# AdaLN mixture-of-experts and FFN kernel: the first 512 tokens loaded in 32x32 blocks and transposed on VectorE

### Which function is being tuned?

```python
def moe(x, cond_8):                  # shared MLP plus the best two of 8 experts, I = 1024
    w, sel = top_k(softmax(cond_8), 2)           # per batch; w normalised
    return mlp(x, shared) + sum(w[e] * mlp(x, expert[sel[e]]))
    # mlp(x) = (gelu_tanh(x @ gate) * (x @ up)) @ down
def ffn(h):                          # one expert per batch, chosen from the last token
    k = argmax(softmax(gelu(h[:, -1] @ Wp1 + bp1) @ Wp2 + bp2))
    r = gelu(h @ W1[k] + b1[k]) @ W2[k] + b2[k]
    return h + 0.3 * (r @ Wo + bo)
out = x + ffn(moe(x, cond_8))
```

### What was edited?

Half 1 of the first batch is no longer loaded in rows and transposed by TensorE. Eight loads of 64 KB, four on each of two queues, place its 32x32 blocks at transposed block positions, in runs of 128 bytes; two VectorE transposes of 128x512 then turn each block within itself, into SBUF. Half 1 is loaded a second time, in rows, much later. The 8 loads stand ahead of others in the queues; the load of `cond_8` moves from ScalarE's queue to GpSimd's. The three idle products go, and `WARM` becomes 6 (twelve matmuls on zeros). A copy of `x01` out of PSUM goes.

```diff
-    WARM = 4
+    WARM = 6
-        x01 = w2_t[:, 0:HALF]
+        x0_raw = f_raw[:, 0:KH * HALF].rearrange("p (k n) -> p k n", k=KH)
+        x01, x11 = (w2_t[:, k * HALF:(k + 1) * HALF] for k in range(KH))
-        def load_x_tile(eng, i):
-            eng.dma_start(xo[:, 0, TH + i, :], x_v[0, :, TH + i, :]).then_inc(x_tile_loaded[i], 16)
+        def load_x_block(eng, k, g):
+            eng.dma_start(x0_raw[g * QB:(g + 1) * QB, k, :].rearrange("j (r i) -> j r i", i=QB),
+                          in_blocks(x[0, HALF:S, :], k, g)).then_inc(xb_loaded[k], 16)
         # SyncE's queue
+            for g in (0, 1):
+                load_x_block(sp, 0, g)
             load_first("g", shared_gate, 0, first_loaded["g"])
-            for i in (0, 2):
-                load_x_tile(sp, i)
+            for g in (0, 1):
+                load_x_block(sp, 1, g)
             load_first("u", shared_up, 0, first_loaded["u"])
             load_x(0, 0)
...
                         if C == CHUNKS:
+                            sp.wait_ge(x_turned, KH)
+                            load_x(0, 1)
         # GpSimd
+            pool.dma_start(logit[:, :, :], cond_8.partition_broadcast(P)).then_inc(cond_loaded, 16)
         # ScalarE
-            sc.dma_start(logit[:, :, :], cond_8.partition_broadcast(P)).then_inc(cond_loaded, 16)
-            for i in (1, 3):
-                load_x_tile(sc, i)
+            for k in range(KH):
+                for g in (2, 3):
+                    load_x_block(sc, k, g)
...
-            sc.wait_ge(x_transposed, 1)
-            sc.activation(xT_hi[0][:, 2, :], acc[:, 1, 0, :], ACT.Copy).then_inc(x_hi_done, 1)
+            sc.wait_ge(x_turned, 1)
+            sc.activation(xT_hi[0][:, 2, :], x01, ACT.Copy).then_inc(x_hi_done, 1)
...
-                    sc.wait_ge(x_split, KH)
-                    sc.activation(x01, acc[:, 1, 0, :], ACT.Copy).then_inc(x01_kept, 1)
         # VectorE
-            ve.wait_ge(x_transposed, KH)
-            ve.tensor_copy(xT_hi[0][:, 3, :], acc[:, 1, 1, :]).then_inc(x11_hi_done, 1)
+            for k, turned in enumerate((x01, x11)):
+                ve.wait_ge(xb_loaded[k], 16 * GROUPS)
+                ve.transpose(turned, x0_raw[:, k, :]).then_inc(x_turned, 1)
+            ve.wait_ge(x_turned, KH)
+            ve.tensor_copy(xT_hi[0][:, 3, :], x11).then_inc(x11_hi_done, 1)
         # TensorE (turn_x now transposes half 0 only, k by k)
             for _ in range(WARM):
                 clear(1, HALF)
-            pe.wait_ge(ident_ready, 1)
-            turn_x(1)
-            idle_product(3)
```

More of the change, by code:

```diff
@@ L223, in adaln_moe_ffn @@
         x_loaded = [sem(f"x_loaded{t}") for t in range(2)]
-        x_tile_loaded = [sem(f"x_tile_loaded{i}") for i in range(TH)]
+        xb_loaded = [sem(f"xb_loaded{k}") for k in range(KH)]
+        x_turned = sem("x_turned")
         first_loaded = {p: sem(f"first_loaded_{p}") for p in ("g", "u")}
@@ L231, in adaln_moe_ffn @@
         x_split = sem("x_split")
-        x01_kept = sem("x01_kept")
         x_summed = sem("x_summed")
@@ L305, in adaln_moe_ffn @@
         inner_act = (act[:, 0, :], act[:, 1, :], h32[:, 0, :], h32[:, 1, :])
-        TILE_ORDER = (1, 0, 3, 2)
         X1_ORDER = ((1, 0), (0, 0), (1, 1), (0, 1))
@@ L640, in _ @@
             for k in range(KH):
-                sc.wait_ge(x_transposed, KH + k + 1)
+                sc.wait_ge(x_transposed, k + 1)
                 sc.activation(xT_hi[0][:, k, :], acc[:, 0, k, :], ACT.Copy).then_inc(x0_hi_done, 1)
@@ L763, in x_lo @@
                         ve.wait_ge(x0_hi_done, k + 1)
-                    ve.tensor_tensor(xT_lo[0][:, 2 * t + k, :], acc[:, t, k, :],
+                    ve.tensor_tensor(xT_lo[0][:, 2 * t + k, :], (x01, x11)[k] if t else acc[:, 0, k, :],
                                      xT_hi[0][:, 2 * t + k, :].bitcast(fp32), ALU.subtract).then_inc(x_split, 1)
@@ L768, in x_sums @@
                 if n == 0:
-                    ve.wait_ge(x01_kept, 1)
-                    ve.wait_ge(x_transposed, 4)
+                    ve.wait_ge(x_turned, KH)
+                    ve.wait_ge(x_transposed, KH)
                     ve.tensor_tensor(x_sum[XT1], x01, acc[:, 0, 0, :], ALU.subtract).then_inc(x_summed, 1)
@@ L773, in x_sums @@
                     ve.wait_ge(x_summed, 1)
-                    ve.tensor_tensor(x_sum[XV2], x_sum[XT1], acc[:, 1, 1, :], ALU.add).then_inc(x_summed, 1)
+                    ve.tensor_tensor(x_sum[XV2], x_sum[XT1], x11, ALU.add).then_inc(x_summed, 1)
                 elif n == 2:
-                    ve.tensor_tensor(x_sum[XV3], x01, acc[:, 1, 1, :], ALU.add).then_inc(x_summed, 1)
+                    ve.tensor_tensor(x_sum[XV3], x01, x11, ALU.add).then_inc(x_summed, 1)
                 else:
@@ L922, in add_moe @@
                     q = 2 * (1 - u) + i
[L923 to L927, removed]
+                    ve.wait_ge(x_loaded[1 - u], 16 * b + 16)
                     ve.wait_ge(c_turned, 4 * b + 2 * u + i + 1)
@@ L1308, in final, with turn_x @@
                         last.then_inc(sum_done, 1)
[L1310 to L1326, removed]
+            def turn_x():
+                pe.wait_ge(ident_ready, 1)
+                pe.wait_ge(x_loaded[0], 16)
+                for k in range(KH):
+                    for i in range(TH):
+                        last = pe.transpose(acc[:, 0, k, i * P:(i + 1) * P],
+                                            xo[:, 0, i, k * P:(k + 1) * P], ident[:, :])
+                    last.then_inc(x_transposed, 1)
             def first_tile():
@@ L1339, in first_tile @@
                             pe.matmul(o, wl, xh, start=False, stop=False, skip_group_check=True)
-                        turn_x(0)
+                        turn_x()
                         for k, (wh, wl, xh, xl) in enumerate(terms):
```

### What does the profiler show before the change?

The page is one execution under the profiler, slowest core; times in us unless marked ns, Lnnn a source line. Parts: engine busy times, 40 slices in busy tenths (PEclk is TensorE's granted clock), DMA queues, the critical chain, the costliest instruction groups (busy, mean ns, idle before and its releaser), DMA issues.

```text
span 430.4 us, 6511 instructions
## 1 busy us (share of the span) xinstructions
PE 425.8 (99%) x2011; PEld 354.1 (82%) x2011; DVE 358.8 (83%) x617; ACT 297.0 (69%) x531; POOL 11.6 (3%) x22
## 2 busy tenths in 40 slices
PE   8999999999999999999999999999999999999997
PEld 5888888888888888887888778888888888889897
DVE  4987889998998999889799888989899984668863
ACT  5566686777878786877778888687787865574350
POOL 2800000000000000000000000000000000000000
PEclk9999999999999999999999999999999999999999
DMA  7522831211120221112012111611211000014102
GB/s 241 169 69 61 174 109 50 74 50 50 49 74 25 56 69 49 50 49 74 26 59 65 47 51 50 153 57 50 73 46 28 3 0 0 2 49 101 61 0 99
DMA packets 43953, 27.57 MB, mean 64 GB/s; under 512 B 19888, under 2 KB 43184, under 8 KB 43920
## 3 DMA queue, kind: packets, MB, share of 16 engines
q1 hardware_dynamic: 42832, 26.10, 21.5%
q0 software_dynamic: 512, 0.66, 0.7%
q10 hardware_dynamic: 576, 0.40, 0.3%
HBM read 25.05 MB, written 2.10 MB: 63 GB/s over the span
## 4 chain that ended last, share of the span: by engine, by line
PE 98%; ACT 1%; issue 0%; DVE 0%; ACTq 0%
PE turn L1129 63%; PE acc L1129 31%; PE acc L1355 1%; PE acc L1272 1%; PE acc L1317 1%; ACT L536 1%; ACT turn L600 0%; PE turn L1338 0%; ACT h_hi L591 0%; ACT xT_hi L636 0%; PE turn L1346 0%; PE turn L1343 0%; PE turn L1347 0%; PE turn L1339 0%; PE turn L1350 0%
## 5 line engine op out<-in xcount | busy, mean ns | idle before, releaser
L1129 PE MATMUL turn<-xT_hi,w_lo 128*128 128x512 f32 (+1 forms) x368 | 140.4, 381 | 0.2 <-ACT turn L600 0.2
L1129 PE MATMUL turn<-xT_lo,w_hi 128*128 128x512 f32 (+1 forms) x368 | 139.8, 380 | 0.0
L1129 PE MATMUL turn<-xT_hi,w_hi 128*128 128x512 f32 (+1 forms) x368 | 139.8, 380 | 0.0
L591 ACT ACTIVATE h_hi<-h 128x512 fp32r<-128x512 f32 x96 | 60.3, 628 | 44.1 <-DVE h L822 44.0
L832 DVE TENSOR_TENSOR h_lo<-h,h_hi 128x512 fp32r<-128x512 f32 x96 | 66.8, 696 | 19.2 <-ACT h_hi L591 17.5
L1129 PEld LDWEIGHTS turn<-xT_hi,w_lo 128*128 128x128 f32 x368 | 69.2, 188 | 14.2 <-ACT turn L600 1.1
L1129 PEld LDWEIGHTS turn<-xT_hi,w_hi 128*128 128x128 f32 x368 | 69.2, 188 | 13.1
L1129 PEld LDWEIGHTS turn<-xT_lo,w_hi 128*128 128x128 f32 x368 | 69.2, 188 | 12.9
L1129 PE MATMUL acc<-h_hi,w_lo 128*128 128x512 f32 x192 | 75.0, 390 | 0.0
L1129 PE MATMUL acc<-h_hi,w_hi 128*128 128x512 f32 x192 | 74.7, 389 | 0.0
L1129 PE MATMUL acc<-h_lo,w_hi 128*128 128x512 f32 x192 | 74.7, 389 | 0.0
(11 more groups left out here) (164 smaller groups left out, 469.7 us busy)
## 6 DMA issues: line engine op xcount, KB each, us to landing
w_raw<-n_L_cond_skill_gate_dram SPq DMA_DIRECT2D x16, 256.0 KB, 3.1
w_raw<-in_L_cond_skill_up_dram SPq DMA_DIRECT2D x16, 256.0 KB, 3.0
w_raw<-n_L_cond_skill_down_dram SPq DMA_DIRECT2D x16, 256.0 KB, 2.8
w_raw<-_L_cond_shared_down_dram SPq DMA_DIRECT2D x8, 256.0 KB, 2.9
w_raw<-_L_cond_shared_gate_dram SPq DMA_DIRECT2D x7, 256.0 KB, 3.1
w_raw<-in_L_cond_shared_up_dram SPq DMA_DIRECT2D x7, 256.0 KB, 2.9
out_dram<-xo SPq DMA_DIRECT2D x7, 256.0 KB, 2.2
xo<-in_x_dram SPq DMA_DIRECT2D x3, 512.0 KB, 5.7
```

The lines of the kernel that those rows point to most:

```text
L591: sc.activation(h_hi[:, m % RING, :], h32[:, m % 2, :], ACT.Copy).then_inc(h_hi_done, 1)
L1129: ins = pe.matmul(o, l, r, start=start and i == 0, stop=stop and i == len(passes) - 1, skip_group_check=True)
```

### What were the times without the change?

| | before |
|---|---|
| median of three runs | 432.47 us |
| profiled execution, own time | 432.24 us |
| its span | 430.4 us |
| TensorE matmul busy | 425.8 us (99%) |
| VectorE busy | 358.8 us (83%) |
| ScalarE busy | 297.0 us (69%) |
| chain that ended last, on TensorE | 98% |

### What happened to the run time?

Change in run time: +0.33%.

The changed kernel takes 433.62 us, the median of 15 runs (432.45 to 436.61), against 432.52 us before (15 runs beside it, 431.66 to 433.47). The medians differ by 1.10 us, 0.25%. The ratio of the two sets of runs, which is not the quotient of the medians, is 1.0033, 95% interval 1.0019 to 1.0047: slower by about 0.3%. The spread is as telling as the median: the runs before lie within 1.8 us, those after within 4.2 us, and the long ones put the means further apart than the medians (433.83 against 432.49 us). The profiled execution after is one of the shortest, 432.45 us with a span of 430.6 us, so its trace shows only part of the loss.

A forecast was written before the change was run, and what follows sets the result against it. TensorE was taken as the bound, with only the start mattering. Tile 0's 0.5 us earlier start is lost waiting for half 0 and the rest moves back 0.5 us: 432.47 + 0.5, about 433.0 us, range 431.6 to 434.4 us.

The forecast's parts named there:

- TensorE bounds the kernel and only the first ten microseconds matter: Whole kernel: 98% of the chain that ended last is TensorE, which hardly pauses once tile 0 has begun at 7.63 us.
- Tile 0 was to start at 7.1 us: Start of the kernel: VectorE transposes replace TensorE's eight, so tile 0 starts near 7.1 us, 0.5 us earlier.
- The transposes: Before tile 0: two VectorE transposes of 0.70 us each, the first over at 6.3 us, ScalarE's rounding 0.6 us later.
- its table load: ScalarE before its rounding: 1.28 us, released by the condition over another queue; may take back part of the earlier start.
- its other branch: If half 0 comes in time, the earlier start stays and the time is about 431.9 us; faster was given 0.14.
- Half 0 was to land near 9.2 us: Inside tile 0: half 0 lands after its transposes' 8.63 us, TensorE waits, the early start is lost, 0.5 us more.
- two more issues ahead of it: DMA queue at the start: two more issues stand before half 0's load, issued at 2.71 us before the change.
- 1.7 us of added DMA work: DMA at the start: half 1's 512 KB cost about 3.3 us in place of 1.6 us, partly in idle DMA time.
- The rate of the short runs: Half 1's loads in runs of 128 bytes: about 157 GB/s at a full share, against about 337 for row loads.
- The sum without the clock: Whole kernel: 432.47 + 0.5, about 433.0 us, no change by the bound of 0.2%; same was given 0.53.
- the strongest way to slower: Tile 0: half 0 lands at 10 us, 1.4 us late, then matmuls at half rate; about 434.5 us; slower 0.33.

### Why was the prediction right or wrong?

The forecast was 433.0 us, no change, with slower as the next likeliest; 433.62 us was measured against 432.52 us before, a ratio of 1.0033.

The loss of 1.10 us between the medians has two causes. Two more matmuls on zeros at the start, which act on TensorE's clock, took 0.56 us of it back (433.62 to 433.06 us); issuing the load of half 0 one place earlier took back another 0.39 us (to 432.67 us); what is left cannot be told from the noise.

The main cause is TensorE's clock. The change took the eight transposes and the three idle products that had filled TensorE from 4.9 us until tile 0, and four more matmuls on zeros do not fill the gap: TensorE is idle for 1.0 to 1.5 us before tile 0 in two traces of the changed kernel, 0.33 us before. Two matmuls on zeros more, and nothing else, took the time from 433.6 to 433.06 us and the highest from 436.6 to 433.9 us; four fewer took it to 435.25 us. With twelve matmuls on zeros, 15 of 33 executions have a mean granted clock of 0.996 or less; with fourteen, none of 33 (both counts take in kernels that differ only in their loads). That column can miss a low stretch, but the times bear it out: with fourteen no execution took more than 433.92 us. The one such execution with a trace, of the kernel with twelve and half 0 issued earlier, shows the clock at 0.50 from 7.5 to 10.9 us, after 2.2 us without a matmul, and tile 1 begun 1.6 us later than in the trace with fourteen and the same loads. In that kernel the six executions that kept the clock took 432.39 us at the median, level with the kernel before, and the six that lost it 434.02 us.

Why only some executions lose the clock has a likely reason in the rows: the zeros are a fixed number, not a fixed time. Where the clock rises early, they are over early, and the gap is longest: twelve took 5.27, 4.85 and 4.19 us in three traces, with 1.01, 1.53 and 2.21 us idle behind them, and the last is the one in which the clock fell. The Trainium skill says on its page "TensorE: Matmul & The Clock Gate", section "What's actually happening", that "the default state is throttled, and activity releases the throttle"; the traces agree, with matmuls 0.43 us apart from 1.20 us on and 0.23 us apart after the rise. What is shown is the effect of the number of matmuls on zeros. That it acts through the length of the gap, and not through the work ahead of it, rests on that one trace: a trace with fourteen still had 1.29 us idle and kept the clock, and no run changed the gap alone.

The points of the prediction, one by one:

- That TensorE bounds the kernel and only the first ten microseconds matter was right. In the traces, which leave most of the long executions out, nearly every difference lies ahead of tile 1; some 0.15 us of the profiled execution came later.
- Tile 0 was to start at 7.1 us, 0.5 us earlier. It started at 7.47 us, 0.16 us earlier. The transposes were as quick as said (two in 1.32 us, the first over near 6.4 us). ScalarE's rounding began only at 6.72 us, behind its table load of 5.32 to 6.60 us, which waits for the condition and began at 4.98 us before. The prediction named this and left it out of the sum. So its other branch, half 0 in time and 431.9 us, did not come out either: with half 0 in time and the clock held, the kernel took 432.67 us. No run put the condition's load back on its old queue.
- Half 0 was to land near 9.2 us and to take the early start back. It landed at 8.5, 8.6, 8.7 and 9.0 us in four traces with the load in its new place, and TensorE waited for it, by 0.17 and 0.40 us in two of them. With fourteen matmuls, issuing it one place earlier was worth 0.39 us (433.06 to 432.67 us). The wait was right, its cause only in part: the prediction named two more issues ahead of it, but put it down mostly to 1.7 us of added DMA work by the runs of 128 bytes. With runs of 1 KB in the same places the time was 433.08 us and half 0 landed at 9.2 us. Its place in the queue counts, then, and the length of the runs ahead of it does not; why it still took 4.7 to 5.6 us from its issue stays open.
- The rate of the short runs was about right: some 157 GB/s at a full share was worked out, 161 at a share of 0.96 was measured, against 362 at 1.07 for row loads. The Trainium skill's page "DMA: Bandwidth & Descriptors", section "Specifications", wants 512 bytes or more for the full rate, and the trace agrees. The slowness of the short runs fell into DMA time that had been partly idle: from 1.2 to 4.9 us the share had been 0.59 before.
- The sum without the clock was right in size: 0.5 us was forecast, and with the clock held up by fourteen matmuls the kernel is 0.6 us slower (433.06 against 432.43 us). That is luck in part, for the landing of half 0 behind it was worked out mostly from the length of the runs, which proved not to matter.
- The step that failed is the clock's place. A stretch of matmuls at half rate stood only in the strongest way to slower (434.5 us, just above the stated range), as the result of half 0 landing at 10 us. Half 0 landed no later than 9.2 us in any trace, and in the one trace that shows a fall the clock fell before tile 0 began, not in its middle. It belonged in the sum, tied to the gap before tile 0: it adds 0.56 us to the median and takes "no change" to slower.

With both undone, fourteen matmuls and half 0 one place earlier, the kernel is level with the one before (432.67 us, ratio 0.9998 to 1.0016), and tile 1 begins at 11.33 us in its trace, 11.34 us before. VectorE's transposes in place of TensorE's so bring nothing measurable, even with these two costs taken away; the later table load was left in place.

Open stays what the clock did in the executions without a trace, above all in the longest: 436.61 us, more than any of the four with eight matmuls on zeros (435.54 us at most). Open too is whether a pause of the same length anywhere else would do the same.

### What carries over to other kernels?

Work that is taken from TensorE at a start may have been keeping its clock: look at how long TensorE is idle before its first real product, and keep that gap short. Here two more matmuls on zeros were enough. A matmul of 512 columns took 0.43 us before the clock rose and 0.23 us after, so a fixed number of filler matmuls can end much sooner in one execution than in another; count it at the faster rate. Judge such a change by the spread of many executions, since one trace can miss the loss. An earlier start is worth only what the next load allows; see what the change puts ahead of that load in its queue.

### What did the runs show of the hardware?

- The granted clock of the records misses a cold start. With eight matmuls on zeros it reads 1.00 throughout while the matmuls are 0.43 us apart; the spacing is the safer reading. The 1.00 in every slice of the kernel before is to be read with that in mind: its first eight matmuls took 3.60 us too.
- The granted clock fell to 0.50 after 2.2 us without a matmul in one trace, and did not in traces with 1.0, 1.3 and 1.5 us. The low stretch lasted from 7.5 to 10.9 us, with TensorE busy throughout from 7.6 us, and delayed tile 1 by 1.6 us.
- At fourteen matmuls on zeros, loading the same 512 KB in runs of 1 KB rather than 128 bytes changed the time by 0.02 us, though the DMA's busy share at the start went from 0.93 to 0.71.
